# A mixture-of-experts stage on one NeuronCore: a fourth head's weights summed on GpSimd, and where the third addition and the transposes stand

## The chip, the cores and the metric

The kernel runs on one core of a Trainium2 chip. The metric is the device time of one execution in microseconds (us): the median of three runs, and beside it one execution taken by the profiler. Steps and times within the profile count from the start of its span.

## What is computed

Eight samples of 192 tokens (64 image patches and 128 text tokens) of width 256, 1536 tokens in all, in float32. Patch embedding and a 16-head attention come first; the change lies in the last stage, which adds to each token a dense part and an expert part.

```python
h = h + attention(layernorm(h))            # earlier stages
x = layernorm(h)
q = x @ W_q.T                              # 4 heads, two halves of 64
sim = q . keys                             # (2, tokens, 4 heads, 64 keys)
sx, ix = top_k(sim[0], 8); sy, iy = top_k(sim[1], 8)
all = sx[:, None] + sy[None, :]            # 64 candidate sums per head
scores, pk = top_k(all, 8)                 # 8 experts of 1024 per head
w = silu((x . down_embed[expert]) * softmax(scores))
experts = sum over 4 heads and 8 experts of w * up_embed[expert]
dense = silu(x @ W_up.T) @ W_down.T
out = h + dense + experts
```

## The kernel before

**Tiles and steps.** The expert stage works on 12 tiles of 128 tokens (TILES = 12), tokens on the partitions. It gathers nothing: for every head it builds all 1024 expert weights of a token, most of them zero, adds the heads and multiplies by the whole `up_embed`. `steps` (line 217) is the same schedule for four engines: step(-1), step(0), a hardware loop over steps 1 to 8 (two per turn), then steps 9, 10, 11 and 12 written out. The flags a, b, c, d of a step say what it holds: a, projection and norm of tile t+2; b, the selection for tile t+1; c, the expert weights of tile t; d, the output of tile t-1. Each engine has its own in-order program; they meet only in semaphores (`wait_ge`, `then_inc`).

**One step on each engine.**
- VectorE (step at 698): `last_dots`, four `gates` (650, expert product x probability, reads PSUM banks 2 and 3), then the selection for t+1: `max` over the scores (725), the candidate sums `cand` (727), `ntop` (730, raises f_arg), the best sums (734), `nbest` (736, raises f_arg again); the mask product W0 (`weights`, 663: expert weight where the rank product is not negative, into `wh[:, 0]`); eight index searches (743) and four replacements (746); W1; the hidden state of t+2 (588 to 592); the reciprocal (756); `last_expert` (677, corrects one element of `wh[:, 1]`); three selection operations (761, 763, 766); norm (596), count (774); W2; `finish` of t-1 (685); W3; two reductions (783, 786).
- GpSimd (step at 437): probability products of heads 0 and 1 of tile t+1 (416, wait for ScalarE's exponentials), the norm of t+2 (382, 384), `counts` (430, 432), `add_pair(t, 0)`, probability products of heads 2 and 3, `add_pair(t, 1)` (425). The two additions make wh0 + wh1 and wh2 + wh3 of tile t. Tiles 10 and 11 have only the first.
- TensorE (step at 1278): `out_projection(t+2)` (1125), rank product of head 0 (`count_less_rank`, 1231, banks 0 and 1), `weights_T(t-1)` (1238: transposes of the two sums, accumulated in banks 4 and 5, which adds them), `expert_dots(t+1)` (1216, banks 2 and 3, after the gates), rank product 1 (after W0), `down` (1244), rank product 2 (after W1), `up(t-1)` (1248), `f_T` (1131), rank product 3 (after W2), key products (1138), `dense_up` (1224), transposes of nr (1327). The last tiles go through `drain` (1252).
- ScalarE (step at 974): four `silu` (936), `last_silu` (944), `w_copies(t-1)` (972: the transposed weights to SBUF, for `up`), `exponentials(t+1)` (951 to 961, preceded by a table load), `indices` (966, 967), then fT, sim, dense silus and nrT.
- SyncE brings the attention result of tile t+4 (265) and stores finished tiles (261).

**What the change touches.** The additions' helper and their place (lines 421 to 425 and 446 to 452), the waits of W0 to W3 (666, 667), the place of `w_copies` (980), and on TensorE `weights_T`, its waits and its place (1234, 1255, 1271, 1291 to 1298). The weight sums of before, as TensorE adds them:

```python
for e in range(EC):
    for h in heads:                       # (0, 2); in the drain (0, 2, 3)
        last = mm(bank[4 + e // 4][:, (e % 4) * P:(e % 4 + 1) * P], wh[:, h, e * P:(e + 1) * P],
                  ident[:], start=(h == heads[0]), stop=(h == heads[-1]), is_transpose=True)
```

f_wh counts the mask products (four per tile), f_sum the additions (two per tile), f_trw the groups of transposes, f_arg ntop and nbest (two per selected tile).

Of the kernel before, what the change touches and what calls it, by code (L numbers as in the profile page):

```python
# [12 lines left out]
TILES = B * N // P  # L13
# [24 lines left out]
def build_program(nc, patches, txt, ln1_g, ln1_b, tokW, tok_b, ln2_g, ln2_b, norm_g, norm_b, Wq, Wkv,  # L38
                  q_scale, k_scale, null_k, null_v, Wout, WupT, WdownT, Wr, keysT, downT, upE, out):
    fp32, fp16, u32 = mybir.dt.float32, mybir.dt.float16, mybir.dt.uint32  # L40
    ALU = mybir.AluOpType
# [4 lines left out]
    with ctx:  # L46
# [5 lines left out]
        def tmp(name, shape, dt=fp32):  # L52
            return phase.enter_context(nc.sbuf_tensor(name, shape, dt))
# [119 lines left out]
        wh = tmp("wh", [P, RH, EXPERTS])  # L173
# [27 lines left out]
        f_stats, f_rstd, f_norm, f_trf, f_fT, f_simp, f_sim, f_up, f_act, f_dotp = \  # L201
# [76 lines left out]
        def _(pool):  # L278
# [101 lines left out]
            def ffn_norm(t):  # L380
                wait_alone(pool, f_stats, 2 * t + 2, "pool")
                nc.gpsimd.tensor_scalar(frs[:], fmv[:, 1:2], EPS, None, ALU.add).then_inc(f_rstd, 1)
                pool.wait_ge(f_rstd, 2 * t + 1)
                nc.gpsimd.tensor_tensor(frs[:], frs[:], half[:, 0:1], ALU.pow).then_inc(f_rstd, 1)
# [33 lines left out]
                    e[:, RH * EX + h * NKEY:RH * EX + (h + 1) * NKEY].unsqueeze(1).broadcast_to([P, EX, NKEY]),  # L418
                    ALU.mult).then_inc(f_px, 1)

            def add_pair(t, k):
                pool.wait_ge(f_wh, 4 * t + 2 * k + 2)
                if k == 0:
                    pool.wait_ge(f_last, t + 1)
                nc.gpsimd.tensor_tensor(wh[:, 2 * k, :], wh[:, 2 * k, :], wh[:, 2 * k + 1, :], ALU.add).then_inc(f_sum, 1)  # L425

            def counts(t):
                pool.wait_ge(f_ohx, 3 * t + 1)
# [8 lines left out]
            def step(t, slot, a, b, c, d):  # L437
                prob_slot[0] = 1 - slot
                if b:
                    probabilities(t + 1, 0)  # L440
                    probabilities(t + 1, 1)
                if a:
                    ffn_norm(t + 2)
                if b:
                    counts(t + 1)
                if c:
                    add_pair(t, 0)
                if b:
                    probabilities(t + 1, 2)
                    probabilities(t + 1, 3)  # L450
                if c and not (isinstance(t, int) and t >= TILES - 2):
                    add_pair(t, 1)

            steps(pool, step)

# [1 line left out]
        def _(dve):  # L457
# [205 lines left out]
            def weights(t, h, at=0):  # L663
                dve.wait_ge(f_sil, 4 * t + h + 1)
                dve.wait_ge(f_dif, 4 * t + h + 1)
                if h == 0 and (not isinstance(t, int) or t > 0):
                    dve.wait_ge(f_trw, t)
                nc.vector.scalar_tensor_tensor(  # L668
                    out=wh[:, h, :], in0=psum[:, at * 512:at * 512 + EXPERTS], scalar=0.0,
                    in1=gsil[:, h].rearrange("p x y -> p (x y)"), op0=ALU.is_ge, op1=ALU.mult).then_inc(f_wh, 1)  # L670
# [121 lines left out]
        def _(ac):  # L792
# [171 lines left out]
            def indices(t):  # L964
                ac.wait_ge(f_sel, t * SEL_LEN + SEL_IDX)
                nc.scalar.copy(tixf[:], tix[:, 0]).then_inc(f_tix, 1)
                nc.scalar.activation(tiy[:], tix[:, 1], ACT.Copy, scale=32.0).then_inc(f_tix, 1)

            def w_copies(t):
                ac.wait_ge(f_trw, t + 1)  # L970
                for k in range(2):
                    nc.scalar.copy(wT[:, 4 * k:4 * k + 4, :].rearrange("p c n -> p (c n)"), bank[4 + k][:]).then_inc(f_wT, 1)

            def step(t, slot, a, b, c, d):
                other = 1 - slot
                if c:
                    for h in range(RH):
                        silu(t, h)
                    last_silu(t, slot)
                if d:  # L980
                    w_copies(t - 1)
                if b:
                    exponentials(t + 1, other)
                    indices(t + 1)
                if a:
                    fT_copy(t + 2, slot)
                    sim_copy(t + 2, slot)
                if b:
                    dense_silu(t + 1, other, 0)
                    dense_silu(t + 1, other, 1)  # L990
                    ac.wait_ge(f_trn, t + 2)
                    nc.scalar.copy(nrT[:].rearrange("r h n -> r (h n)"),
                                   bank[7][0:NKEY + EX, 0:DIM].bitcast(fp16)).then_inc(f_nrT, 1)
# [4 lines left out]
        def _(pe):  # L998
# [214 lines left out]
            def expert_dots(t, slot):  # L1213
                for k in range(2):
                    for c in range(DC):
                        last = mm(bank[2 + k][:], fT[:, slot, c, :], down_sb[:, c, k * 512:(k + 1) * 512],  # L1216
                                  start=(c == 0), stop=(c == DC - 1))
                    last.then_inc(f_dotp, 1)
# [12 lines left out]
                    last = mm(bank[at + k][:], nrT[:, h, :], spread[:, k * 512:(k + 1) * 512], start=True, stop=True)  # L1231
                last.then_inc(f_dif, 1)

            def weights_T(t, heads=(0, 2)):

                for e in range(EC):
                    for h in heads:
                        last = mm(bank[4 + e // 4][:, (e % 4) * P:(e % 4 + 1) * P], wh[:, h, e * P:(e + 1) * P],  # L1238
                                  ident[:], start=(h == heads[0]), stop=(h == heads[-1]), is_transpose=True)
                last.then_inc(f_trw, 1)  # L1240
# [11 lines left out]
            def drain(t, slot):  # L1252
                pe.wait_ge(f_act, 2 * t + 2)
                pe.wait_ge(f_wh, 4 * t)
                pe.wait_ge(f_sum, 2 * t - 1)
                weights_T(t - 1, (0, 2, 3))
                pe.wait_ge(f_nrT, t + 1)
                count_less_rank(t, 0)
                down(1 - slot, range(FC // 2))
                pe.wait_ge(f_gate, 4 * t + 4)  # L1260
                count_less_rank(t, 1, 2)
                down(1 - slot, range(FC // 2, FC))
                pe.wait_ge(f_wh, 4 * t + 1)
                count_less_rank(t, 2)
                pe.wait_ge(f_wT, 2 * t)
                up(t - 1, range(EC // 2))
                pe.wait_ge(f_wh, 4 * t + 2)
                count_less_rank(t, 3, 2)
                up(t - 1, range(EC // 2, EC))
                down(slot, range(FC), 6)  # L1270
                pe.wait_ge(f_sum, 2 * t)
                pe.wait_ge(f_last, t + 1)
                pe.wait_ge(f_wh, 4 * t + 4)
                weights_T(t, (0, 2, 3))
                pe.wait_ge(f_wT, 2 * t + 2)
                up(t, range(EC), 6)

            def step(t, slot, a, b, c, d):
                if not b:
                    if c:  # L1280
                        drain(t, slot)
                    return
                other = 1 - slot
                if a:
                    out_projection(t + 2)
                if c:
                    pe.wait_ge(f_nrT, t + 1)
                    if d:
                        pe.wait_ge(f_wh, 4 * t)
                    count_less_rank(t, 0)  # L1290
                if d:
                    pe.wait_ge(f_act, 2 * t + 2)
                    pe.wait_ge(f_sum, 2 * t)
                    weights_T(t - 1)
                if b:
                    if c:
                        pe.wait_ge(f_gate, 4 * t + 4)
                    expert_dots(t + 1, other)
                if c:
                    pe.wait_ge(f_wh, 4 * t + 1)  # L1300
                    count_less_rank(t, 1)
                if d:
                    down(other, range(FC))
                if c:
                    pe.wait_ge(f_wh, 4 * t + 2)
                    count_less_rank(t, 2)
                if d:
                    pe.wait_ge(f_wT, 2 * t)
                    up(t - 1, range(EC))
                if a:  # L1310
                    f_T(t + 2)
                if c:
                    pe.wait_ge(f_wh, 4 * t + 3)
                    count_less_rank(t, 3)
                if a:
                    key_scores(t + 2, slot)
                if b:
                    dense_up(t + 1, other, 0)
                    if a:
                        pe.wait_ge(f_sim, t + 3)  # L1320
                    dense_up(t + 1, other, 1)

                    pe.wait_ge(f_nr, 2 * t + 4)
                    if d:
                        pe.wait_ge(f_res, t)
                    for h in range(RH):
                        last = nc.tensor.transpose(bank[7][0:NKEY + EX, 0:DIM].bitcast(fp16)[:, h * P:(h + 1) * P],
                                                   nr[:, h, :], ident16[:])
                    last.then_inc(f_trn, 1)
# [46 lines left out]
```

## Time and profile before

| | us |
|---|---|
| three runs | 657.92, 660.53, 661.18; median 660.53 |
| profiled execution | 658.23 |
| its span | 656.4 |
| busy: TensorE products, VectorE, ScalarE, GpSimd | 602.4, 532.3, 447.5, 371.4 |

The rows further below come from this one execution. In the timeline a row gives the start, the time from the first start to the last end of the merged instructions, the engine (PE is TensorE, PEld its weight loads, DVE VectorE, ACT ScalarE, POOL GpSimd), line, operation, output and input tiles, and how many; in brackets the engine's idle time before it and what ended it. A merged row of products overlaps the next one a little, since products are pipelined; start-to-start distances tell what they cost.

### The profile page before, as it was taken

How to read it: one execution, taken by the hardware profiler on the slowest of the kernel's cores; microseconds unless marked ns; L12 is line 12 of the kernel's file. 1: busy time of each engine (PE TensorE's matmuls, PEld its weight loads, DVE VectorE, ACT ScalarE, POOL GpSimd, SP SyncE). 2: the span in 40 equal slices, each digit the busy share in tenths (PEclk: the TensorE clock that was granted, in tenths of full speed). 3: DMA queues.
4: the chain of work that ended last, by engine and by line, in shares of the span. 5: the costliest groups of instructions: out<-in, count | busy, mean ns of one | idle time of the engine just before them, and what ended most of it. 6: DMA issues, size and time to landing. Idle time of an engine off the chain costs nothing.

```text
span 656.4 us, 15058 instructions
## 1 busy us (share of the span) xinstructions
PE 602.4 (92%) x4369; PEld 488.7 (74%) x4369; DVE 532.3 (81%) x1817; ACT 447.5 (68%) x1355; POOL 371.4 (57%) x454
## 2 busy tenths in 40 slices
PE   1957999999999999999897859999999999999897
PEld 1846888888888888888774627877877787787676
DVE  4583788888889888888854888999999999999891
ACT  1477688888888888888852648558557756855840
POOL 7384555556665555666620554756674684675550
PEclk9979899999999999999998879999999999999999
DMA  8950000000000000000000011010000002000000
GB/s 258 341 188 1 1 0 1 2 1 0 0 0 0 0 0 0 0 2 0 1 1 0 1 32 33 1 33 32 29 2 32 32 0 81 7 8 9 1 8 17
DMA packets 19271, 19.06 MB, mean 29 GB/s; under 512 B 2194, under 2 KB 17698, under 8 KB 18980
## 3 DMA queue, kind: packets, MB, share of 16 engines
q1 hardware_dynamic: 19236, 18.64, 8.3%
q8 instruction: 16, 0.26, 0.2%
q14 instruction: 19, 0.16, 0.1%
HBM read 12.87 MB, written 1.57 MB: 22 GB/s over the span
## 4 chain that ended last, share of the span: by engine, by line
PE 50%; DVE 18%; POOL 14%; issue 9%; ACT 5%; POOLq 1%; DMA 1%; DVEq 1%; SPq 0%; ACTq 0%
POOL rn L351 8%; PE psum L1125 6%; PE psum L1248 6%; PE psum L1244 6%; PE psum L1224 6%; PE psum L1216 5%; PE psum L1138 4%; DVE ss L549 3%; PE psum L1054 3%; PE psum L1238 3%; POOL pbias L366 3%; DVE S L564 3%; PE psum L1231 3%; DVE pTs L572 2%; PE psum L1075 2%
## 5 line engine op out<-in xcount | busy, mean ns | idle before, releaser
L416 POOL TENSOR_TENSOR pxy<-epx 128x1024 f32<-128x1024 f32 x48 | 90.3, 1903 | 74.2 <-ACT epx L953 74.2
L806 ACT ACTIVATE S<-S,rowmin 96x98 f32<-96x98 f32 (+1 forms) x256 | 103.5, 406 | 42.1 <-DVE rowmin L564 41.3
L564 DVE CUSTOM_DVE_ANT_0 S<-psum,pbias 96x98 f32<-96x98 f32 (+1 forms) x256 | 63.6, 302 | 39.3 <-POOL pbias L366 20.7
L351 POOL TENSOR_TENSOR rn<-rn,half 128x12 f32<-128x12 f32 x32 | 75.7, 2366 | 2.7
L366 POOL TENSOR_TENSOR pbias<-dist,slope 96x292 f32<-96x292 f32 x64 | 53.8, 842 | 33.4 <-POOL rn L351 13.3
L668 DVE SCALAR_TENSOR_TENSOR wh<-psum,gsil 128x1024 f32<-128x1024 f32 x48 | 58.5, 1221 | 10.0 <-PE psum L1231 7.8
L582 DVE TENSOR_SCALAR S<-S,rrec 96x98 f32<-96x98 f32 (+1 forms) x256 | 63.3, 307 | 2.3
L1054 PE MATMUL psum<-Wq_sb,xnT 128*128 128x128 f32 (+1 forms) x384 | 61.4, 284 | 0.0
L1054 PE MATMUL psum<-Wkv_sb,aT 128*128 128x128 f32 (+1 forms) x384 | 59.9, 280 | 0.0
L652 DVE SCALAR_TENSOR_TENSOR pxy<-psum,rz,pxy 128x1024 f32<-128x1024 f32 x48 | 58.2, 1274 | 0.0
L349 POOL TENSOR_SCALAR rn<-ss 128x12 f32<-128x12 f32 x32 | 10.9, 342 | 82.1 <-DVE ss L549 82.1
L425 POOL TENSOR_TENSOR wh<-wh 128x1024 f32<-128x1024 f32 x22 | 52.0, 2364 | 5.8 <-DVE wh L677 5.8
L1054 PEld LDWEIGHTS psum<-Wq_sb,xnT 128*128 128x128 f32 x384 | 52.3, 198 | 0.4 <-issue 0.3
L1085 PE MATMUL psum<-ident,S 96*98 96x96 f32 (+1 forms) x384 | 47.3, 258 | 5.3 <-DVE S L582 5.3
L1054 PEld LDWEIGHTS psum<-Wkv_sb,aT 128*128 128x128 f32 x384 | 52.2, 197 | 0.0
L1085 PEld LDWEIGHTS psum<-ident,S 96*98 96x98 f32 (+1 forms) x384 | 33.1, 129 | 23.2 <-DVE S L582 15.0
L1224 PEld LDWEIGHTS psum<-fT,Wup_sb 128*128 128x128 f32 x384 | 45.7, 195 | 6.0 <-issue 5.8
L1075 PE MATMUL psum<-kT,qT 64*96 64x98 f32 (+1 forms) x512 | 47.8, 305 | 2.3 <-POOL kT L356 1.1
L1064 PE MATMUL psum<-Wkv_sb,aTv 128*128 128x128 f32 (+1 forms) x384 | 48.5, 276 | 0.0
L936 ACT ACTIVATE gsil<-pxy 128x1024 f32<-128x1024 f32 x48 | 47.5, 1053 | 1.1 <-DVE pxy L652 0.2
L572 DVE COPY pTs<-psum 98x576 f32<-98x576 f32 x64 | 47.9, 748 | 0.0
L1098 PE MATMUL psum<-pTs,V 98*64 98x192 f32 (+1 forms) x512 | 45.6, 298 | 2.4 <-DVE pTs L572 2.4
(147 smaller groups left out, 1467.0 us busy)
## 6 DMA issues: line engine op xcount, KB each, us to landing
oTs<-oT SPq DMA_DIRECT2D x8, 512.0 KB, 3.5
Wkv_sb<-Wkv SPq DMA_DIRECT2D x1, 2048.0 KB, 9.5
oT<-patches SPq DMA_DIRECT2D x4, 384.0 KB, 7.4
out<-hid SPq DMA_DIRECT2D x12, 128.0 KB, 1.7
Wq_sb<-Wq SPq DMA_DIRECT2D x1, 1024.0 KB, 5.0
Wout_sb<-Wout SPq DMA_DIRECT2D x1, 1024.0 KB, 11.6
Wup_sb<-WupT SPq DMA_DIRECT2D x1, 1024.0 KB, 13.6
down_sb<-downT SPq DMA_DIRECT2D x1, 1024.0 KB, 10.9
```

The lines of the kernel that those rows point to most:

```text
L351: nc.gpsimd.tensor_tensor(rn[:], rn[:], half[:, 0:4 * TPG], ALU.pow).then_inc(a_rn, 1)
L366: nc.gpsimd.tensor_tensor(pbias[:, hh, :], dist[:], slope[:, bass.ds(m * 2 + hh, 1)].broadcast_to([QB, SC]), ALU.mult).then_inc(a_bias, 1)
L416: nc.gpsimd.tensor_tensor(pxy[:, h], e[:, h * EX:(h + 1) * EX].unsqueeze(2).broadcast_to([P, EX, NKEY]), e[:, RH * EX + h * NKEY:RH * EX + ...
L564: nc.vector.tensor_tensor_reduce(out=S[:, b, hh, lo:lo + cnt], in0=bank[3 + hh][0:QB, lo:lo + cnt], in1=pbias[:, hh, lo:lo + cnt], scale=1 ...
L572: nc.vector.tensor_copy(pTs[:], psum[0:KA, 5 * 512:7 * 512].rearrange("p (h n) -> p h n", h=2) [:, :, 0:3 * QB]).then_inc(a_pT, 1)
L582: nc.vector.tensor_scalar(x, x, rrec[:, b, 2 * hh + q:2 * hh + q + 1], None, ALU.mult).then_inc(a_nm, 1)
L668: nc.vector.scalar_tensor_tensor(out=wh[:, h, :], in0=psum[:, at * 512:at * 512 + EXPERTS], scalar=0.0, in1=gsil[:, h].rearrange("p x y -> ...
L806: nc.scalar.activation(S[:, b, hh, lo:lo + cnt], S[:, b, hh, lo:lo + cnt], ACT.Exp, bias=rowmin[:, b, hh, q:q + 1], scale=-1.0, accum_out= ...
L1054: last = mm(bank[t // 2][:, ((t % 2) * 2 + j) * P:((t % 2) * 2 + j + 1) * P], lhs[:, c, t * P:(t + 1) * P], w[:, c, bass.ds(m * P, P)], st ...
L1075: last = mm(bank[3 + hh][0:QB, at:at + cnt], qT[lo:lo + DH, s, b * N + q * QB:b * N + (q + 1) * QB], kT[lo:lo + DH, s, b, 0:cnt], start=Tr ...
L1085: last = nc.tensor.transpose(bank[5 + hh][0:cnt, k * QB:(k + 1) * QB], S[:, b, hh, at:at + cnt], ident[0:QB, 0:QB])
L1224: last = mm(bank[4 + k][:, j * P:(j + 1) * P], Wup_sb[:, c, f * P:(f + 1) * P], fT[:, slot, c, :], start=(c == 0), stop=(c == DC - 1))
```

## The change

Four heads' weights are now added by GpSimd alone, in three additions: wh1 += wh0, wh3 += wh2, wh3 += wh1. The third waits for the second and for f_arg at 2t+6. TensorE transposes only wh3 of a finished tile (8 transposes in place of 16), and does so behind the expert products instead of ahead of them. Tiles 10 and 11 have one addition and 24 transposes as before, now of wh1, wh2 and wh3. On VectorE the four mask products get waits of their own for the sums and transposes of the tile before. On ScalarE `w_copies` stands behind the exponentials and the index copies.

```diff
-            def add_pair(t, k):
-                pool.wait_ge(f_wh, 4 * t + 2 * k + 2)
-                if k == 0:
+            def add_heads(t, into, other):
+                if into == 1:
+                    pool.wait_ge(f_wh, 4 * t + 2)
                     pool.wait_ge(f_last, t + 1)
-                nc.gpsimd.tensor_tensor(wh[:, 2 * k, :], wh[:, 2 * k, :], wh[:, 2 * k + 1, :], ALU.add).then_inc(f_sum, 1)
+                elif other == 2:
+                    pool.wait_ge(f_wh, 4 * t + 4)
+                else:
+                    pool.wait_ge(f_sum, 3 * t + 2)
+                    pool.wait_ge(f_arg, 2 * t + 6)
+                nc.gpsimd.tensor_tensor(wh[:, into, :], wh[:, into, :], wh[:, other, :], ALU.add).then_inc(f_sum, 1)
...
                 if c:
-                    add_pair(t, 0)
+                    add_heads(t, 1, 0)
                 if b:
                     probabilities(t + 1, 2)
                     probabilities(t + 1, 3)
                 if c and not (isinstance(t, int) and t >= TILES - 2):
-                    add_pair(t, 1)
+                    add_heads(t, 3, 2)
+                    add_heads(t, 3, 1)
...
             def weights(t, h, at=0):
                 dve.wait_ge(f_sil, 4 * t + h + 1)
                 dve.wait_ge(f_dif, 4 * t + h + 1)
-                if h == 0 and (not isinstance(t, int) or t > 0):
-                    dve.wait_ge(f_trw, t)
+                if isinstance(t, int) and t == TILES - 1:
+                    if h < 2:
+                        dve.wait_ge(*((f_sum, 3 * t - 2), (f_trw, t))[h])
+                elif not isinstance(t, int) or t > 0:
+                    dve.wait_ge(*((f_sum, 3 * t - 2), (f_sum, 3 * t), (f_sum, 3 * t), (f_trw, t))[h])
...
-                if d:
-                    w_copies(t - 1)
                 if b:
                     exponentials(t + 1, other)
                     indices(t + 1)
+                if d:
+                    w_copies(t - 1)
...
-            def weights_T(t, heads=(0, 2)):
+            def weights_T(t, heads=(3,)):
...
             def drain(t, slot):
                 pe.wait_ge(f_act, 2 * t + 2)
                 pe.wait_ge(f_wh, 4 * t)
-                pe.wait_ge(f_sum, 2 * t - 1)
-                weights_T(t - 1, (0, 2, 3))
+                pe.wait_ge(f_sum, 3 * t - 2)
+                weights_T(t - 1, (1, 2, 3))
...
-                pe.wait_ge(f_sum, 2 * t)
+                pe.wait_ge(f_sum, 3 * t - 1)
                 pe.wait_ge(f_last, t + 1)
                 pe.wait_ge(f_wh, 4 * t + 4)
-                weights_T(t, (0, 2, 3))
+                weights_T(t, (1, 2, 3))
...
                     count_less_rank(t, 0)
-                if d:
-                    pe.wait_ge(f_act, 2 * t + 2)
-                    pe.wait_ge(f_sum, 2 * t)
-                    weights_T(t - 1)
                 if b:
                     if c:
                         pe.wait_ge(f_gate, 4 * t + 4)
                     expert_dots(t + 1, other)
+                if d:
+                    pe.wait_ge(f_act, 2 * t + 2)
+                    pe.wait_ge(f_sum, 3 * t)
+                    weights_T(t - 1)
```

## Rows read from the trace of the kernel before

**Rows 1.** Windows: each engine's busy us (count) in 23 us of the loop; PEclk, DMA.

```profile
433.00:456.00 23.00, 23.00 (x123) 17.50 (x122) 21.47 (x64) 14.83 (x38) 14.44 (x11) 1.00 0.07 23
```

**Rows 2.** Waits, 408 to 600 us: in total, times, longest.

```profile
DVE wh L668 <- PE psum L1231: 4.4, 17, 0.3
```

**Rows 3.** Timeline, VectorE: start, us, engine line op, tiles, count [idle <-releaser].

```profile
502.34 1.23 DVE L668 SCALAR_TENSOR_TENSOR wh<-psum,gsil 128x1024 f32<-128x1024 f32 x1 [0.23 <-PE psum L1231]
...
508.13 0.41 DVE L774 TENSOR_REDUCE count<-chosen 128x32 f32<-128x256 f32 x1
...
519.21 1.10 DVE L725 MAX8 top<-sim 128x8 f32<-128x64 f32 x8
...
521.78 0.17 DVE L736 TENSOR_SCALAR nbest<-best 128x4 f32<-128x4 f32 x1
...
524.30 0.22 DVE L743 FIND_INDEX8 tix<-top,sim 128x8 uint32<-128x64 f32 x1
...
525.71 1.22 DVE L668 SCALAR_TENSOR_TENSOR wh<-psum,gsil 128x1024 f32<-128x1024 f32 x1 [0.23 <-PE psum L1231]
...
528.13 0.18 DVE L756 RECIPROCAL rz<-zs 128x4 f32<-128x4 f32 x1
```

**Rows 4.** Timeline, TensorE, same step.

```profile
519.81 1.91 PE L1238 MATMUL psum<-ident,wh 128*128 128x128 f32 x16
...
521.56 3.60 PE L1216 MATMUL psum<-down_sb,fT 128*128 128x512 f32 x8
525.00 0.60 PE L1231 MATMUL psum<-spread,nrT 80*128 80x512 f16 x2
...
529.32 3.62 PE L1248 MATMUL psum<-up_sb,wT 128*128 128x256 f32 x16
532.77 0.38 PE L1131 MATMUL psum<-ident,fn 128*128 128x128 f32 x2
```

**Rows 5.** Timeline, step 10 (no attention tile), by engine.

```profile
609.92 2.37 POOL L425 TENSOR_TENSOR wh<-wh 128x1024 f32<-128x1024 f32 x1
...
612.43 1.94 PE L1238 MATMUL psum<-ident,wh 128*128 128x128 f32 x16 [1.41 <-POOL wh L425]
...
615.15 0.17 DVE L736 TENSOR_SCALAR nbest<-best 128x4 f32<-128x4 f32 x1
...
617.64 0.60 PE L1231 MATMUL psum<-spread,nrT 80*128 80x512 f16 x2
...
618.76 1.22 DVE L668 SCALAR_TENSOR_TENSOR wh<-psum,gsil 128x1024 f32<-128x1024 f32 x1
...
625.94 0.60 PE L1231 MATMUL psum<-spread,nrT 80*128 80x512 f16 x2 [0.35 <-DVE wh L668]
```

**Rows 6.** Timeline, GpSimd, the step of rows 3.

```profile
508.62 1.27 POOL L430 TENSOR_TENSOR ohx<-ohx,count 128x512 f32<-128x512 f32 x1 [2.48 <-DVE count L774]
...
516.47 2.38 POOL L425 TENSOR_TENSOR wh<-wh 128x1024 f32<-128x1024 f32 x1
...
524.86 3.76 POOL L416 TENSOR_TENSOR pxy<-epx 128x1024 f32<-128x1024 f32 x2 [6.01 <-ACT epx L953]
```

**Rows 7.** Timeline, step 1.

```profile
402.68 0.17 DVE L736 TENSOR_SCALAR nbest<-best 128x4 f32<-128x4 f32 x1
...
403.00 1.91 PE L1238 MATMUL psum<-ident,wh 128*128 128x128 f32 x16
...
408.89 1.23 DVE L668 SCALAR_TENSOR_TENSOR wh<-psum,gsil 128x1024 f32<-128x1024 f32 x1 [0.28 <-PE psum L1231]
```

**Rows 8.** Timeline, ScalarE, the step of rows 3.

```profile
521.76 1.07 ACT L972 COPY wT<-psum 128x512 f32<-128x512 f32 x2
...
527.91 0.19 ACT L961 ACTIVATION_READ_ACCUMULATOR epx<-best,nbest 128x1 f32 x1
```

**Rows 9.** Timeline, GpSimd and VectorE, step 0.

```profile
380.89 3.76 POOL L416 TENSOR_TENSOR pxy<-epx 128x1024 f32<-128x1024 f32 x2 [5.88 <-ACT epx L953]
...
381.32 0.22 DVE L743 FIND_INDEX8 tix<-top,sim 128x8 uint32<-128x64 f32 x1
```

## The prediction

> **What bounds the kernel now.** The page first: the change touches only the expert stage, which runs from about 360 us to the end, and there TensorE and VectorE are both near full. The window table says how near: in 23 us, about one step of the loop, TensorE is busy for all of it and VectorE for 21.47 [rows 1]. So I read the waits next, over 408 to 600 us: VectorE's mask products (L668) wait 4.4 us in all for TensorE's rank products (L1231), 17 times, never more than 0.3 [rows 2]. Neither engine is far ahead of the other. A step lasts 23.36 us, read from its second mask product, which I call W1 (502.34 and 525.71; the four of a step are W0 to W3) [rows 3].
>
> The timeline then shows the stretch that the change rearranges. TensorE runs the transposes at 519.81, the expert products at 521.56 and the second rank product at 525.00, and W1 starts 0.71 behind the start of that product [rows 3, 4]. VectorE makes nbest, its last word on the candidate sums, until 521.78 + 0.17 = 521.95, then W0, the eight index searches and four replacements, and W1 at 525.71. I call the end of nbest NB. From NB to W1 is **3.76 us** now. VectorE's own work there is 3.44: in step 10, where no attention tile makes TensorE late, nbest ends at 615.32 and W1 starts at 618.76 without idle before it [rows 5].
>
> **The change part by part.**
>
> *TensorE.* Sixteen transposes take 521.56 - 519.81 = 1.75 us, 0.109 each [rows 4]. One sum in place of two leaves eight, 0.87, so 0.88 less in each of the steps 1 to 10. The last two tiles keep 24 transposes each. The 0.32 before W1 is the one place where TensorE's load is visible to VectorE (its wait before W3 is for a rank product that itself waited for W2), so even a much lighter TensorE would give back 0.3 a step. What matters is the order of events around W1.
>
> *GpSimd.* One more addition of 2.36 us, ten times, 23.6 us in all. The first two of a tile stand where the two stood. The third waits for f_arg at 2t+6, which nbest of the next step raises: VectorE starts its counts at step -1, so step s brings f_arg to 2s+4. It could have run from 516.47 + 2.38 = 518.85, and now cannot start before NB = 521.95. GpSimd is idle there, until its next probability product at 524.86 [rows 6]. Queued behind the waiting addition are just these products, then the norm and the counts. The addition ends at 524.39, so the products are not later than now; they can come 0.47 earlier, as the exponentials do too (below). The added work costs nothing on GpSimd itself; its lateness does, on another engine.
>
> *Who waits for the third sum.* TensorE's eight transposes, behind them in its queue the second rank product, and with that W1; W1 and W2 also wait for the sum directly, but that is over sooner. The new chain, each link from a row: NB to the start of the addition 0.08, as count (ends 508.13 + 0.41 = 508.54) releases GpSimd at 508.62 [rows 3, 6]; addition 2.36; its end to the first transpose 0.14 (609.92 + 2.37 = 612.29, transpose 612.43) [rows 5]; eight transposes 0.87; rank product to W1 0.71. Sum **4.16 us** against 3.76: W1 is 0.40 late. The release of GpSimd for just this wait isn't shown. Below it could be 0; above, the 0.14 of GpSimd releasing TensorE, the longest release in these rows. I take 0.08, the row of the same two engines. The expert products, moved ahead, run from 519.81 to 523.25, and TensorE then stands for 1.3 us until 524.53. Their own wait, for the gates, is over by then (the gates stand ahead of all work on the candidates in VectorE's queue, and that had begun at 519.21), so the move itself is free.
>
> From W1 round to the next NB nothing shortens. VectorE fills that stretch, and TensorE's work from the second rank product on (down products, third rank product, up products at 529.32) moves with W1 as one piece, at the same offsets [rows 4]. So the whole step grows by 0.40. Eight steps have this form, 2 to 9: **8 x 0.40 = +3.2**.
>
> *Step 1.* TensorE is itself late here: NB is 402.68 + 0.17 = 402.85, but the transposes start only at 403.00 and W1 at 408.89 [rows 7]. Here the third sum would be ready at 405.43, before the expert products, now first, end (403.00 + 3.44 = 406.44). Then 0.87 and 0.71: W1 at 408.02, **-0.87**. W0 also loses a wait for the transposes, but only into that same gain.
>
> *Step 10.* Second rank product at 615.32 + 0.08 + 2.36 + 0.14 + 0.87 = 618.77 instead of 617.64. Down and up products follow it back to back, so the fourth rank product comes 7.77 behind (525.00 to 532.77), at 626.54 instead of 625.94: **+0.60** [rows 4, 5]. VectorE no longer waits for the late exponentials in this step, but then waits for TensorE instead.
>
> *ScalarE.* w_copies (two, together 1.07, at 521.76) go behind the exponentials and the indices, so the exponentials start 1.1 earlier and end near 527.0 instead of 527.91 + 0.19 = 528.10 [rows 8]. The reciprocal now starts at 528.13, 0.03 behind them, so up to 0.03 a step may come back; I count nothing. The copies then run from 527.1 to 528.2, and the up products that need them start at 525.41 + 4.32 = 529.73: covered by 1.5 us; in step 1 by only 0.2. No DMA is moved, and SP's stores wait for the same results.
>
> *VectorE's waits.* W0 needs the first sum of the tile before, made half a step earlier; W1 and W2 the third, done before the transposes; W3 the transposes, done long before. In the drain W0 loses a wait, and the 24 transposes stay ahead of the rank products: 0.
>
> Sum: -0.87 + 3.2 + 0.60 = **+2.9 us**. The profiled execution took 658.2 (a span of 656.4 and 1.8 around it), so 661.1; the median of the three runs lies 2.3 above it, so the forecast is 660.5 + 2.9 = **663.4 us**.
>
> *A rule against the trace.* The addition will run beside W0 and the index searches. Beside GpSimd's probability products (380.89 to 384.65) a search took 0.22, as it does with GpSimd idle (524.30), and those two products took 3.76, as elsewhere [rows 3, 6, 9]. So I price the overlap at 0. The Trainium skill, SBUF — State Buffer, "SBUF: two separate sides", says that a VectorE operation with two SBUF inputs and a GpSimd operation that reads SBUF exclude each other for their whole length. By that, a search that counted as having two inputs would stand still beside the addition; what that would cost is the second rival.
>
> **Rivals.** *The sum is not late; faster.* If the addition ended before the expert products do (so started by 520.75, 1.2 us before NB), W1 would start at VectorE's own pace: 0.32 a step off, 8 x 0.32 = 2.6, with 0.87 in step 1 and about 0.5 in step 10: -4.0, **656.5 us**. Against it: nbest must raise the count first. For it: I may misread the count by one step.
>
> *Searches shut out; clearly slower.* If searches and addition exclude each other, the group of searches and replacements (3.44 less the 1.22 of a mask product, 2.22 us) starts when the addition ends, NB + 2.44, and W1 comes at NB + 4.66: 0.50 more a step, ten times 5.0, in all +7.9, **668.4 us**. It decides once that group is slowed by over 0.7 us, since the late chain covers so much. Against it: [rows 9].
>
> *The clock falls in TensorE's new pause.* In step 10 it already stood 1.41 us before the transposes, and the sixteen took 1.94, against 1.91 in the full loop [rows 4, 5]. Were transposes, rank product and down products (4.8 us) at 1.2 GHz, it would be +4.8 a step, over 700 us. *Nothing moves:* if neither the pin nor TensorE's load reaches VectorE, 660.5.
>
> **How the numbers follow.** Forecast 0.80, faster rival 0.10, searches 0.05, clock 0.02, nothing 0.03. A measurement of this kernel can tell about 0.5%, 3.3 us, from no change, and the forecast lies just inside. Of its 0.80 I put 0.42 within, 0.36 beyond on the slow side (a release of 0.14 instead of 0.08 alone adds 0.5), 0.02 faster. With the rivals: faster 0.09, same 0.48, slower 0.43. The forecast's own bounds are +2.2 to +3.5 (a release of 0 or of 0.14, in steps 2 to 10); with the spread of the runs (657.9 to 661.2) around that, a part of the faster rival below and nearly all of the way to the next one above, the range is 658.0 to 668.0.
>
> **What would show it.** Right: W1 4.1 to 4.3 us behind the end of nbest in steps 2 to 9, with idle of 0.6 to 0.8 ended by TensorE; a pause of about 1.3 us before L1238 ended by GpSimd's L425; steps of 23.7 to 23.8 us; searches still 0.22. Wrong: a step under 23.36, an addition that starts before nbest ends, searches or additions longer than now, or a granted clock under 1.00 between 410 and 600 us.

## The result, and the profile after

The changed kernel takes 660.74 us (median of 22 runs) against 658.18 (22 runs) of the kernel before: ratio 1.0033, 95% interval 1.0018 to 1.0048, that is 1.2 to 3.2 us slower. The profiled execution took 662.07, its span 660.3.

First the window table, 190 us of the loop (columns as in [rows 1]): the kernel before, then the changed one. The sums of the window rows are of equal length, so they compare directly.

```profile
410.00:600.00 190.00, 190.00 (x992) 145.28 (x991) 177.21 (x514) 123.07 (x322) 120.98 (x83) 1.00 0.07 22
```

```profile
410.00:600.00 190.00, 181.98 (x915) 136.01 (x914) 174.94 (x505) 122.17 (x324) 139.79 (x90) 1.00 0.07 22
```

TensorE (first figure after the length) stood still for 8 us where it had never stood; VectorE's share fell too (177.2 to 174.9), GpSimd's rose by 19. The clock stayed at 1.00. The waits of the changed kernel, 408 to 602 us (total, times, longest), name the releaser:

```profile
POOL wh L430 <- DVE nbest L745: 25.1, 8, 3.2
...
PE psum L1247 <- POOL wh L430: 8.0, 8, 1.1
...
DVE wh L677 <- issue: 5.3, 9, 1.1
...
DVE wh L677 <- PE psum L1240: 2.1, 8, 0.3
```

The third addition (L430) waits for nbest, the transposes (L1247) for the addition. VectorE's mask products still wait 2.1 us for rank products; the 5.3 us booked as "issue" hold the wait before W1, 0.51 in a step (below), for which the view names no releaser. Timelines of one full step, VectorE, GpSimd and TensorE, against [rows 3, 4, 6]:

```profile
522.21 0.43 DVE L736 TENSOR_TENSOR cand<-top 128x256 f32<-128x256 f32 x1
522.55 0.17 DVE L739 TENSOR_SCALAR ntop<-top 128x8 f32<-128x8 f32 x1
522.78 0.60 DVE L743 MAX8 best<-cand 128x8 f32<-128x64 f32 x4
523.54 0.17 DVE L745 TENSOR_SCALAR nbest<-best 128x4 f32<-128x4 f32 x1
523.75 1.23 DVE L677 SCALAR_TENSOR_TENSOR wh<-psum,gsil 128x1024 f32<-128x1024 f32 x1
...
527.82 1.23 DVE L677 SCALAR_TENSOR_TENSOR wh<-psum,gsil 128x1024 f32<-128x1024 f32 x1 [0.51 <-issue]
```

```profile
523.79 2.35 POOL L430 TENSOR_TENSOR wh<-wh 128x1024 f32<-128x1024 f32 x1 [3.16 <-DVE nbest L745]
526.09 3.76 POOL L416 TENSOR_TENSOR pxy<-epx 128x1024 f32<-128x1024 f32 x2
```

```profile
521.60 3.60 PE L1225 MATMUL psum<-down_sb,fT 128*128 128x512 f32 x8
526.19 1.09 PE L1247 MATMUL psum<-ident,wh 128*128 128x128 f32 x8 [0.99 <-POOL wh L430]
527.12 0.60 PE L1240 MATMUL psum<-spread,nrT 80*128 80x512 f16 x2
```

Read the chain: nbest ends at 523.71; addition 523.79 to 526.14; transposes 526.19; second rank product 527.12; W1 527.82. That is 4.11 us from NB to W1, against 3.76 before. NB stands at 428.50, 451.87 ... 615.32 in the kernel before and at 428.91, 452.60 ... 618.47 in the changed one, so a step takes 23.70 us instead of 23.36.

Between the two profiled executions, which differ by 3.9 us of span, the time splits by these marks so:

| stretch | before | after | difference | forecast |
|---|---|---|---|---|
| start to NB of step 1 (no changed work) | 402.85 | 404.35 | +1.50 | 0 |
| NB of step 1 to NB of step 2 | 25.65 | 24.56 | -1.09 | -0.87 |
| NB of step 2 to NB of step 10 (8 steps) | 186.82 | 189.56 | +2.74 | +3.2 |
| NB of step 10 to the end | 41.08 | 41.83 | +0.75 | +0.60 |

The first line is a difference between two executions and not of the change: the first nbest, ahead of any changed work, ended at 360.86 and 362.34, so 1.48 of the 1.50 was there already, and in the nine traces with nbest on VectorE it ended anywhere from 359.51 to 362.62. The other three sum to +2.40 us, inside the measured 1.2 to 3.2.

The last line hides another path. In step 10 TensorE, in the changed kernel, stood 1.65 us for the gates, and then:

```profile
615.86 5.32 PE L1225 MATMUL psum<-down_sb,fT 128*128 128x512 f32 x8 [1.65 <-DVE pxy L658]
621.11 1.06 PE L1247 MATMUL psum<-ident,wh 128*128 128x128 f32 x8
```

```profile
616.00:619.00 3.00, 3.00 (x4) 0.50 0.00 0
```

The window (length, TensorE busy, granted clock, DMA) shows the clock at 0.50, which is 1.2 GHz; the kernel before had 1.00 from 600 us to its end. The expert products took 5.32 instead of 3.60, and the transposes waited for them and not for the third sum, ready at 620.96. With the 0.05 from sum to transposes of the full step they would have started at 621.01, so the slow clock cost 0.1 here.

### The profile page after: what moved, and what is told of

It reads as the page before. It is cut to its first block, busy times and chain, and to the rows that moved or that the text cites. A ratio compares the mean times of both kernels' runs of the same rounds, so it can differ in the third digit from the quotient of the medians.

```text
span 660.3 us, 14934 instructions
## 1 busy us (share of the span) xinstructions
PE 600.3 (91%) x4289; PEld 483.8 (73%) x4289; DVE 532.6 (81%) x1817; ACT 446.5 (68%) x1355; POOL 396.5 (60%) x464
## 4 chain that ended last, share of the span: by engine, by line
POOL 27%; PE 23%; DVE 23%; issue 20%; ACT 3%; POOLq 2%; DMA 1%; DVEq 1%; SPq 0%; ACTq 0%
POOL rn L351 8%; POOL wh L430 7%; POOL pxy L416 5%; DVE ss L555 3%; PE psum L1063 3%; POOL pbias L366 3%; DVE S L570 3%; DVE pTs L578 2%; PE psum L1257 2%; PE psum L1253 2%; PE psum L1134 2%; PE psum L1147 2%; PE psum L1084 1%; DVE pxy L658 1%; PE psum L1073 1%
## 5 line engine op out<-in xcount | busy, mean ns | idle before, releaser
L430 POOL TENSOR_TENSOR wh<-wh 128x1024 f32<-128x1024 f32 x32 | 75.5, 2360 | 38.9 <-DVE nbest L745 32.0
L815 ACT ACTIVATION_READ_ACCUMULATOR S<-S,rowmin 96x1 f32 x256 | 47.8, 187 | 0.0
```

Of the source, the lines that this page charges most:

```text
L430: nc.gpsimd.tensor_tensor(wh[:, into, :], wh[:, into, :], wh[:, other, :], ALU.add).then_inc(f_sum, 1)
L815: nc.scalar.activation(S[:, b, hh, lo:lo + cnt], S[:, b, hh, lo:lo + cnt], ACT.Exp, bias=rowmin[:, b, hh, q:q + 1], scale=-1.0, accum_out= ...
```

## The experiments

Theory A was the prediction's: the third sum is late and W1 inherits that. B: the addition slows VectorE's operations that stand beside it, so its place matters. C: the new order itself costs. The pin is the third addition's wait for f_arg. Ratios are to the kernel before, in the same runs.

**Without the pin.**

```diff
                     pool.wait_ge(f_sum, 3 * t + 2)
-                    pool.wait_ge(f_arg, 2 * t + 6)
```

> The changed kernel without the wait for f_arg: the third addition starts when the second ends, about 3 us before nbest ends. Theory A (the third sum is late, and the second mask product W1 inherits that one for one): the transposes find their sum ready, W1 comes at VectorE's own pace, 3.42 us behind nbest, steps 1 to 9 take about 23.0 us, and the time is 3 to 5 us below the kernel before (ratio 0.993 to 0.996). Theory B (a GpSimd addition slows VectorE's two-input operations beside it, whose place matters): the addition now covers the maxima and the candidate sum, which takes 0.42 us; if both exclude each other it starts up to 0.9 us late, steps take 23.3 to 23.9 and the time is within 0.3% of the kernel before or above it. Theory C (the move of the transposes behind the expert products is what costs): as the changed kernel, ratio about 1.003.

Measured 661.75 us, ratio 1.0053 (1.0031 to 1.0074): slower than the kernel before, and not clearly different from the changed one, whose interval overlaps. W1 is at VectorE's own pace (3.51 behind NB), as A wanted, but steps take 23.79 to 23.88 us. VectorE's timeline, then GpSimd's (both additions merged):

```profile
521.62 1.10 DVE L733 MAX8 top<-sim 128x8 f32<-128x64 f32 x8
522.87 1.12 DVE L735 TENSOR_TENSOR cand<-top 128x256 f32<-128x256 f32 x1
523.91 0.16 DVE L738 TENSOR_SCALAR ntop<-top 128x8 f32<-128x8 f32 x1
```

```profile
518.90 4.80 POOL L429 TENSOR_TENSOR wh<-wh 128x1024 f32<-128x1024 f32 x2
```

The candidate sum, 0.43 long in the changed kernel, took 1.12: it ended 0.29 after the third addition (518.90 + 4.80 = 523.70). The maxima ahead of it, beside the same addition, kept their 1.10. So the candidate sum was held until the addition was over, 0.70 a step, more than the 0.60 by which W1 came nearer to NB. The Trainium skill, SBUF — State Buffer, "SBUF: two separate sides", has this: a VectorE operation with two SBUF inputs and a GpSimd operation reading SBUF exclude each other for the whole length of the one that came first. The trace agrees. Theory A alone falls; A and B hold together.

**The pin one operation earlier.**

```diff
-                    pool.wait_ge(f_arg, 2 * t + 6)
+                    pool.wait_ge(f_arg, 2 * t + 5)
```

> The third addition waits for f_arg at 2t+5 (ntop, behind the candidate sum) instead of 2t+6 (nbest): it starts 0.9 to 1.0 us earlier, after the two-input candidate sum. Theory A: the sum is ready at about the end of the expert products, W1 comes 3.4 to 3.5 us behind nbest, steps of 23.0 to 23.1, ratio 0.993 to 0.997. Theory B: no gain over the run without the pin is lost, so faster than it by the 0.4 to 0.9 us a step that the candidate sum would have been held. Theory C: ratio about 1.003.

Measured 665.74, ratio 1.0119 (1.0087 to 1.0150): the worst place of the three, steps of 24.41. I had expected the candidate sum to be the only victim.

```profile
523.36 0.43 DVE L736 TENSOR_TENSOR cand<-top 128x256 f32<-128x256 f32 x1
523.70 0.17 DVE L739 TENSOR_SCALAR ntop<-top 128x8 f32<-128x8 f32 x1
523.93 0.61 DVE L743 MAX8 best<-cand 128x8 f32<-128x64 f32 x4
524.69 1.63 DVE L745 TENSOR_SCALAR nbest<-best 128x4 f32<-128x4 f32 x1
526.23 1.21 DVE L677 SCALAR_TENSOR_TENSOR wh<-psum,gsil 128x1024 f32<-128x1024 f32 x1
```

```profile
523.95 2.34 POOL L430 TENSOR_TENSOR wh<-wh 128x1024 f32<-128x1024 f32 x1 [2.17 <-DVE ntop L739]
```

nbest, four elements a partition, took 1.63 instead of 0.17 and ended at 526.32, with the addition (526.29). The maxima beside the addition kept 0.61. This is why the pin behind nbest is better than the pin behind ntop: it lets both sensitive operations pass.

**Two sums in the new order.** Two additions, sixteen transposes behind the expert products; W1 and W3 wait for them.

```diff
-                    add_heads(t, 3, 1)
...
-            def weights_T(t, heads=(3,)):
+            def weights_T(t, heads=(1, 3)):
```

> The new order (expert products, then transposes; copies behind the exponentials) with the old work: two additions and sixteen transposes, W1 waiting for the transposes. Theory A: nothing is late, the second rank product starts where it did before, W1 3.75 us behind nbest, steps of 23.36, ratio 0.998 to 1.000 (step 1 may give 0.1 to 0.9 us). Theory C: steps of 23.7, ratio 1.003. It also tells what eight transposes fewer are worth: this run less the one without the pin.

Measured 658.77, ratio 0.9998 (0.9977 to 1.0019); steps of 23.36, W1 3.77 behind NB:

```profile
523.50 0.17 DVE L744 TENSOR_SCALAR nbest<-best 128x4 f32<-128x4 f32 x1
527.44 1.23 DVE L676 SCALAR_TENSOR_TENSOR wh<-psum,gsil 128x1024 f32<-128x1024 f32 x1 [0.18 <-issue]
```

The order costs nothing that the runs or the steps show: C falls.

**The copies back ahead of the exponentials.**

```diff
+                if d:
+                    w_copies(t - 1)
                 if b:
                     exponentials(t + 1, other)
                     indices(t + 1)
-                if d:
-                    w_copies(t - 1)
```

> The changed kernel with the copies of the transposed weights back ahead of the exponentials on ScalarE. The copies now wait for the late transposes, about 3.2 us behind nbest, so copies, table load and exponentials start 4 to 5 us later than in the changed kernel; the reciprocal on VectorE waits for them some 2.5 to 3.3 us in each of ten steps. Expected 25 to 33 us above the changed kernel, ratio to before 1.04 to 1.055. If ScalarE had slack there, below 1.01.

Measured 697.86, ratio 1.0603 (1.0559 to 1.0648): 37 us above the changed kernel, more than expected; steps took 27.4 to 27.6 us, 3.7 to 3.9 more than in the changed kernel. The waits, 410 to 640 us, show where:

```profile
DVE rz L765 <- ACT epx L970: 30.6, 9, 3.4
```

The reciprocal waited 3.4 for ScalarE's exponentials where 2.5 to 3.3 were expected, and W1 came at 4.37 behind NB instead of 4.11. Together they put W2 at 13.94 behind NB instead of 10.22, the whole of the longer step. So this move, for which nothing was counted, is a condition of the late transposes.

**nbest on ScalarE.** The third addition may then start behind ntop without holding nbest.

```diff
-                    nc.vector.tensor_scalar(nbest[:], best..., -1.0, None, ALU.mult).then_inc(f_arg, 1)
...
-                    pool.wait_ge(f_arg, 2 * t + 6)
+                    pool.wait_ge(f_arg, t + 3)
...
-                ac.wait_ge(f_arg, 2 * t + 2)
+                ac.wait_ge(f_sel, t * SEL_LEN + 13)
+                nc.scalar.activation(nbest[:], best..., ACT.Copy, scale=-1.0).then_inc(f_neg, 1)
+                ac.wait_ge(f_neg, t + 1)
```

> Theory D, from the two runs before: a GpSimd addition holds VectorE's candidate sum (two SBUF inputs) and even its four-element negation nbest (SBUF to SBUF, one source) until it ends, but not maxima, searches, replacements or mask products (PSUM input). Here ScalarE makes nbest, and the third addition waits for ntop (as in the second run, 0.9 to 1.0 us earlier than in the changed kernel). D: nothing on VectorE is held, the sum is ready about when the expert products end, steps of 22.8 to 23.0 us, ratio to before 0.989 to 0.994. If it is not the negation but GpSimd's early start as such that costs: steps of 24.4, as in the second run, ratio 1.012.

Measured 654.45, ratio 0.9946 (0.9924 to 0.9968): faster than both kernels. Steps of 23.05; VectorE's and TensorE's timelines:

```profile
519.05 0.61 DVE L744 MAX8 best<-cand 128x8 f32<-128x64 f32 x4
519.98 1.23 DVE L678 SCALAR_TENSOR_TENSOR wh<-psum,gsil 128x1024 f32<-128x1024 f32 x1 [0.33 <-DVE best L744]
...
523.45 1.22 DVE L678 SCALAR_TENSOR_TENSOR wh<-psum,gsil 128x1024 f32<-128x1024 f32 x1
```

```profile
521.47 1.09 PE L1249 MATMUL psum<-ident,wh 128*128 128x128 f32 x8 [0.21 <-POOL wh L431]
```

W1 has no wait, TensorE's pause is down to 0.21. Leaving nbest out of VectorE's queue gave almost nothing: W0 now waits 0.33 for the maxima to finish, and in the changed kernel, with nbest between them, it starts 0.37 behind their end (522.78 + 0.60 = 523.38 to 523.75).

**No third addition.** The weights of heads 0 and 1 are left out of tiles 0 to 9.

```diff
                     add_heads(t, 3, 2)
-                    add_heads(t, 3, 1)
```

> The changed kernel without the third addition: TensorE transposes wh3 = wh2 + wh3 only, so the weights of heads 0 and 1 are left out of the output of tiles 0 to 9. It shows what the order and the lighter TensorE are worth when no sum is late. Lateness theory (A): W1 3.42 to 3.5 us behind nbest, steps of 23.0, ratio 0.993 to 0.996, so that lateness costs the changed kernel 0.6 to 0.7 us a step. If the third addition costs by its work and not by its end: ratio near 1.000 or above.

Measured 654.05, ratio 0.9936 (0.9909 to 0.9963); steps of 23.09, W1 3.51 behind NB in the step shown (3.50 in most):

```profile
541.52 0.17 DVE L744 TENSOR_SCALAR nbest<-best 128x4 f32<-128x4 f32 x1
545.20 1.21 DVE L676 SCALAR_TENSOR_TENSOR wh<-psum,gsil 128x1024 f32<-128x1024 f32 x1
```

This is the price of lateness: 23.70 - 23.09 = 0.61 a step. An addition of 2.36 us that is neither late nor beside a sensitive operation costs nothing: the run before had one and stepped in 23.05.

**The pin behind W0.**

```diff
-                    pool.wait_ge(f_arg, 2 * t + 6)
+                    pool.wait_ge(f_wh, 4 * t + 5)
```

> The third addition waits for W0 of the next step (f_wh at 4t+5), 1.2 us later than in the changed kernel. Theory A, one for one: W1 5.3 us behind nbest, steps 2 to 9 of 24.9, in all 10 to 12 us above the changed kernel, ratio to before 1.018 to 1.022. If VectorE or TensorE had slack behind W1: less than 6 us.

Measured 680.21, ratio 1.0347 (1.0313 to 1.0381), 19 us above the changed kernel where 10 to 12 were expected. Of steps 2 to 9 three take 24.97, close to the 24.9 expected, and five 26.55. TensorE's timeline of two successive steps, and its window table in the second (length, busy, granted clock, DMA):

```profile
509.23 1.09 PE L1247 MATMUL psum<-ident,wh 128*128 128x128 f32 x8 [2.17 <-POOL wh L430]
```

```profile
534.19 1.21 PE L1247 MATMUL psum<-ident,wh 128*128 128x128 f32 x8 [2.25 <-POOL wh L430]
535.19 1.06 PE L1240 MATMUL psum<-spread,nrT 80*128 80x512 f16 x2
536.04 4.81 PE L1253 MATMUL psum<-Wdn_sb,act 128*128 128x256 f32 x16
```

```profile
532.00:535.00 3.00, 0.81 (x7) 1.00 0.00 0
535.00:538.00 3.00, 3.00 (x10) 0.51 0.00 0
538.00:541.00 3.00, 3.00 (x14) 0.93 0.00 0
```

In the second step the clock was still 1.00 through the pause of 2.25 us and fell behind it, to 0.51 from 535 to 538, nearly all at 1.2 GHz. The rank product took 1.06 instead of 0.60, the down products 4.81 instead of 3.62, and the step is 1.6 us longer for it. The pause was 2.17 in the three short steps and 2.19 to 2.26 in the five long ones; why the clock fell in these alone is not shown. So the prediction's clock rival is real, but not in the changed kernel's steps 2 to 9, where the pause of 1.0 left the clock at 1.00.

**ntop on ScalarE too,** the addition behind the candidate sum alone.

```diff
-                    nc.vector.tensor_scalar(ntop[:], top..., -1.0, None, ALU.mult).then_inc(f_arg, 1)
...
+                ac.wait_ge(f_sel, t * SEL_LEN + 8)
+                nc.scalar.activation(ntop[:], top..., ACT.Copy, scale=-1.0).then_inc(f_arg, 1)
...
+                    pool.wait_ge(f_sel, (t + 2) * SEL_LEN + 9)
```

> ScalarE makes ntop and nbest, and the third addition waits for the candidate sum alone. Theory D: VectorE is 0.2 us a step shorter than in the run with nbest on ScalarE, steps of 22.6 to 22.8, ratio 0.987 to 0.992; TensorE's own work of about 22.4 us is next. If GpSimd's addition holds the maxima of the candidates as well (they now start beside it): steps of 24 and more.

Measured 655.38, ratio 0.9959 (0.9938 to 0.9981), steps of 23.05: the expected further 0.2 us did not come. VectorE's timeline of that run, and below it of the run with only nbest moved:

```profile
520.99 0.42 DVE L737 TENSOR_TENSOR cand<-top 128x256 f32<-128x256 f32 x1
521.56 0.61 DVE L742 MAX8 best<-cand 128x8 f32<-128x64 f32 x4
```

```profile
518.48 0.43 DVE L737 TENSOR_TENSOR cand<-top 128x256 f32<-128x256 f32 x1
518.82 0.17 DVE L740 TENSOR_SCALAR ntop<-top 128x8 f32<-128x8 f32 x1
519.05 0.61 DVE L744 MAX8 best<-cand 128x8 f32<-128x64 f32 x4
```

With ntop between them or without, the maxima start 0.57 behind the candidate sum: the short negation stood in a gap that is there anyway.

**The same negation in another form.** As the run with the pin behind ntop, and

```diff
-                    nc.vector.tensor_scalar(nbest[:], best[:, :, 0:1]..., -1.0, None,
-                                            ALU.mult).then_inc(f_arg, 1)
+                    nc.vector.tensor_reduce(nbest[:], best[:, :, 0:1], axis=AX.X, op=ALU.max,
+                                            negate=True).then_inc(f_arg, 1)
```

> The second run (third addition waits for ntop) with one instruction changed in form: VectorE negates the best sums by a tensor_reduce over one element (max, negated) in place of a tensor_scalar, same tiles and values. Theory D2, that the addition holds the form tensor_scalar (one SBUF source to SBUF) and not just any small operation after ntop: nbest takes 0.15 to 0.3 us instead of 1.63, steps of 23.0 to 23.1 us, ratio to before 0.993 to 0.996. Theory D3, that any VectorE operation of SBUF to SBUF in that place is held: steps of 24.4, ratio 1.012.

Measured 655.06, ratio 0.9950 (0.9930 to 0.9970), steps of 23.09. The one changed instruction and the addition beside it:

```profile
520.93 0.16 DVE L745 TENSOR_REDUCE nbest<-best 128x4 f32<-128x4 f32 x1
```

```profile
520.19 2.35 POOL L430 TENSOR_TENSOR wh<-wh 128x1024 f32<-128x1024 f32 x1 [2.18 <-DVE ntop L739]
```

0.16 in place of 1.63, with the same tiles, values and place, beside the same addition (520.19 to 522.54). So it is the form of the negation that decides whether it is held. The same section of the Trainium skill names, besides two SBUF inputs, operations in a mode that uses both of VectorE's ports; that tensor_scalar runs here in such a mode, and the reduction doesn't, fits the two rows, but no run reads the mode itself.

**nbest on ScalarE in the kernel before.**

```diff
-                    nc.vector.tensor_scalar(nbest[:], best..., -1.0, None, ALU.mult).then_inc(f_arg, 1)
...
+                nc.scalar.activation(nbest[:], best..., ACT.Copy, scale=-1.0).then_inc(f_neg, 1)
```

> The kernel before with nbest on ScalarE and nothing else changed. If the gain of the run with nbest on ScalarE is that of the lighter TensorE let through (theory A with D), this alone gives nothing: TensorE fills its step here, W1 waits for the rank product, steps of 23.3 to 23.4, ratio 0.998 to 1.001. If that gain was VectorE's shorter program: ratio 0.994 to 0.996.

Measured 659.64, ratio 1.0017 (0.9996 to 1.0039), steps of 23.4 (W1 at 479.65 and 503.09): nothing, as expected. The run before kept nbest on VectorE and was as fast as the one that moved it. Together they say that the gain of the fast versions comes from the lighter TensorE let through, not from VectorE's shorter program.

## Why the prediction was right and wrong

*The third sum is late, and W1 with it:* shown. The chain was forecast at 4.16 us and measured at 4.11; taking the addition out gave 0.61 a step back; with the pin behind W0 it started 1.35 behind NB instead of 0.08, 1.27 later, and the step was longer by the same 1.27 (24.97 against 23.70) where the clock held.

*The sum of the parts:* +2.9 forecast, +2.40 in the traces, 1.2 to 3.2 in the runs. Steps 2 to 9 grew by 0.34 instead of 0.40. The links differ little: the end of the addition to the transposes 0.05 (forecast 0.14), the eight transposes 0.93 (forecast 0.87). Step 1 gave 1.09 instead of 0.87. Step 10 cost 0.75 instead of 0.60, and that it came so near is partly luck: its transposes waited for expert products at half the clock, which the prediction did not have, and not for the third sum.

*The signs:* W1 4.11 behind NB and steps of 23.70 came as said. The idle before W1 was 0.51 and not 0.6 to 0.8, since VectorE's own work to W1 takes 3.50 in a full step (the run without the third addition), where the prediction took 3.44 from step 10. The pause before the transposes was 0.99 and not 1.3: the expert products end later (521.60 + 3.60 = 525.20) than the start-to-start distance of 3.44 says.

*The time itself:* this is the step that failed, the base to which the change was added. "the median of the three runs lies 2.3 above it, so the forecast is 660.5 + 2.9 = 663.4": the kernel before is at 658.18 over 22 runs, so the three runs lay 2.35 too high, and that went into the forecast whole. Against 658.18 the forecast of 663.4 reads as +5.2, twice what was measured (+2.6 between the medians). The sum on the profiled execution, 661.1, is 0.4 from the measured 660.74, but that is luck too: single executions of this kernel lie between 655.2 and 661.2, and one that falls on the median is no sounder base than three that don't.

*Overlap priced at 0:* right for what stands beside the addition in this kernel, W0 and the searches. But the reason was only half seen. I quoted the rule of the Trainium skill for a search that might count as having two inputs and drew nothing from it for the operations that the pin lets pass. So the **faster rival** was priced wrongly: "if the addition started by 520.75, 656.5 us". Starting it early by its wait alone gives 661.75 or 665.74, since the candidate sum or nbest then stands still. Only once nothing sensitive lay beside the sum did it come near its price of -4.0 us: the four runs of that kind, one of them without the third addition, lie by their ratios 2.7 to 4.2 below the kernel before, with steps of 23.05 to 23.09, which is 0.27 to 0.31 off 23.36 where 0.32 was said.

*The searches shut out:* they were not; the replacements too kept their 0.21. *The clock:* 1.00 between 410 and 600 us, as forecast, but not in step 10, where it fell to 0.50. Its price was too high: 4.8 a step was said, and where it fell behind the pin on W0 it cost 1.6.

*ScalarE:* its move was costed at nothing under its cover, which holds; without it the late transposes cost 37 us.

## What to carry to other kernels

Before work is put on GpSimd in a gap, list what VectorE issues in that gap by form: a tensor_tensor on two SBUF tiles and even a four-element tensor_scalar can stand still for the whole GpSimd operation, while another form of the same arithmetic does not. A pin that protects such operations hides their sensitivity and shows up as a late result on a third engine; look for a way to remove the sensitive form, then move the pin. And take a base time from many runs, or forecast the difference alone: three runs were off here by as much as the effect, and one execution can be as well.

## What the runs showed of the hardware

- Beside a GpSimd tensor_tensor of 128x1024 f32 (2.35 us), VectorE's TENSOR_TENSOR on SBUF waited for its end (1.12 in place of 0.43), and TENSOR_SCALAR of 128x4 too (1.63 in place of 0.17). MAX8 (four in 0.61), FIND_INDEX8 (0.22), TENSOR_REDUCE (0.16) and a SCALAR_TENSOR_TENSOR with one PSUM input (1.23) kept their times, and so did MATCH_REPLACE8 (0.21) beside a probability product. GpSimd's addition, there first, was not slowed in either case.
- TensorE's granted clock stayed at 1.00 with a pause of about 1 us in each step of 23.7. Behind pauses of 2.17 us it stayed, behind pauses of 2.19 to 2.26 it fell, to 0.51 from 535 to 538 us in the step shown, at a cost of 1.6 us each time. In the changed kernel's step 10 it fell to 0.50 behind two pauses, 0.93 us and 1.65 us, with one rank product (0.60) between them.
